# Two causal attentions in one kernel: outputs divided bank by bank, narrow maxima paired, causal cuts moved to GpSimd

### Which function is being tuned?

```python
# first attention: 16 heads of 16 columns, 2 key heads
scores = jnp.einsum('bqkgd,bskd->bkgqs', Qg, K) / scale
causal = jnp.triu(jnp.ones((Tx, Tx), bool), k=1)
scores = jnp.where(causal, -jnp.inf, scores)
attn = jax.nn.softmax(scores, axis=-1)
out = jnp.einsum('bkgqs,bskd->bqkgd', attn, V).reshape(Bx, Tx, C)
...
# second attention: 16 heads of 128 columns, 4 key heads, rotary q and k
scores = jnp.einsum('bqhd,bkhd->bhqk', xq, xk) * scale
scores = scores + causal_add[None, None]
probs = jax.nn.softmax(scores, axis=-1)
attn = jnp.einsum('bhqk,bkhd->bqhd', probs, xv).reshape(B, S, q_size)
```

### What was edited?

First attention: a maxima tile narrower than 512 columns is shared by two heads where both fit (128 and 256 columns), and one reduce serves both; the chunks of the last three groups of heads run interleaved, the longest first; the mask on the keys-by-queries scores is no longer added by matmuls, and GpSimd instead fills zeros into the diagonal block of the probabilities, which the weighted sum now waits for. Second attention: the weighted sum of a unit goes through one output bank and then the other, and VectorE divides each bank as it is finished, the first one unit ahead of the second; the first head's queries and keys arrive in parts of 512, 512 and 1,024 columns instead of two of 1,024, and ScalarE's queue issues its loads after the second part has landed.

```diff
+def max_pieces(j, qt):
+    length = (qt + 1) * P
+    rest = length % SLOT0
+    heads = min(2, SLOT0 // rest) if rest else 0
+    return [(j, qt, h, 1, k0, SLOT0) for k0 in range(0, length - rest, SLOT0) for h in range(QUAD)] \
+        + [(j, qt, h, heads, length - rest, rest) for h in range(QUAD if heads == 1 else heads)]
...
-    chunks = [(g, c) for g in range(QUADS) for c in (range(CHUNKS) if g + 1 < QUADS else range(CHUNKS)[::-1])]
+    chunks = [(0, c) for c in range(CHUNKS)] + [(g, c) for c in range(CHUNKS)[::-1] for g in range(1, QUADS)]
...
+            for u, (j, kt) in enumerate(plan.units):
+                if plan.diagonal(u):
+                    off = (kt - CT * plan.chunks[j][1]) * P
+                    pool.wait_ge(exped, 2 + u * 2 + 2)
+                    block_of = prob[:, u % plan.RING, :, off:off + P]
+                    pool.affine_select(out=block_of, in_=block_of, compare_op=ALU.is_ge, fill=0.0, base=0,
+                                       pattern=[[0, QUAD], [1, P]], channel_multiplier=-1).then_inc(cut, 1)
...
-                dve.tensor_reduce(part[:, qt, h, kc:kc + 1], ring_ps[:, i % BANKS, 0:w], AX.X, ALU.max) \
+                dve.tensor_reduce(part[:, qt, h:h + 2 * heads - 1:2, k0 // SLOT],
+                                  slot_of(i)[:, 0:heads * w].rearrange("p (h w) -> p h w", h=heads), AX.X, ALU.max) \
                    .then_inc(ring_used, 1)
...
-                diagonal = kt >= CT * c
                 for h in range(2):
                     rows = slice(h * HALF, h * HALF + MAX0 + 1)
                     ins = pe.matmul(score_ps[:, pair, h, off:CHUNK], ks[rows, g // 2, kt * P:(kt + 1) * P],
                                     qs[rows, 2 * g + pair, c * CHUNK + off:(c + 1) * CHUNK], start=True,
-                                    stop=not diagonal)
-                if diagonal:
-                    for h in range(2):
-                        ins = masked(score_ps[:, pair, h, off:off + P], h, MASK_KQ)
+                                    stop=True)
...
                 pe.wait_ge(exped, 2 + u * 2 + 2)
+                if plan.diagonal(u):
+                    pe.wait_ge(cut, plan.diagonals_to(u))
...
+    PARTS = ((0, CHUNK, 4), (CHUNK, 2 * CHUNK, 12), (2 * CHUNK, T, None))
...
-    def output_before(cls, u):
-        return next((c for c in range(CHUNKS) if (c + 1) * (c + 2) + cls.LAG == u), None)
+    def outputs_before(cls, h, u):
+
+        at = h * cls.UNITS + u
+        return [(head, c, half) for head in (h - 1, h) for c in range(CHUNKS) for half in range(2)
+                if head >= 0 and head * cls.UNITS + (c + 1) * (c + 2) + cls.LAG - 1 + half == at]
...
-            for at in range(0, T, T // 2):
+            for n, (first, last, tiles) in enumerate(plan.PARTS):
                 for to, head in ((q, 0), (kk, H1)):
-                    sp.dma_start(to[:, 0, 0, at:at + T // 2], a["qk1_scr"][head, :, 0, at:at + T // 2]) \
-                      .then_inc(high_in[at // (T // 2)], 16)
+                    sp.dma_start(to[:, 0, 0, first:last], a["qk1_scr"][head, :, 0, first:last]).then_inc(high_in[n], 16)
...
+            def put_out(h, c, half):
+
+                at, i = slice(2 * half, 2 * half + 2), h * CHUNKS + c
+                dve.wait_ge(weighed, plan.RING + h * PU + (c + 1) * (c + 2) - 1 + half)
+                dve.reciprocal(inv[:, at], o_ps[:, at, D1:VO].rearrange("p t o -> p (t o)")).then_inc(inv_ready, 1)
+                dve.wait_ge(inv_ready, 2 * i + half + 1)
+                if half == 0 and i >= 2:
+                    dve.wait_ge(att_low, i - 1)
+                dve.tensor_tensor(att[:, c % 2, at, :], o_ps[:, at, 0:D1],
+                                  bcast(inv[:, at].rearrange("p (t o) -> p t o", o=1), [P, 2, D1]), ALU.mult) \
                    .then_inc(o_used, 1)
...
         def _(act):
+            act.wait_ge(high_in[1], 32)
             act.dma_start(q[:, 1, :, :], a["qk1_scr"][1, :, :, :]).then_inc(q_in[1], 16)
...
-            def weigh(h, u, s):
+            def weigh(h, u, bank):
...
-                    if kp == 0:
-                        pe.wait_ge(o_used, h * CHUNKS + c + 1)
-                kt = 2 * kp + s
-                vh, vl = v[:, g % 2, kt, 0:VO], v[:, g % 2, kt, VL:VL + D1]
-                for t in range(plan.offset(c, kt) // P, CT):
...
+                if kp == 0:
+                    pe.wait_ge(o_used, 2 * (h * CHUNKS + c) + bank + 1)
+                for s in range(2):
+                    kt = 2 * kp + s
+                    vh, vl = v[:, g % 2, kt, 0:VO], v[:, g % 2, kt, VL:VL + D1]
+                    for t in range(max(2 * bank, plan.offset(c, kt) // P), 2 * bank + 2):
...
             pe.wait_ge(high_in[0], 32)
-            for n in range(plan.FIRST):
+            for n in range(plan.PARTS[0][2]):
                 max_tile(0, n)
             pe.wait_ge(high_in[1], 32)
+            for n in range(plan.PARTS[0][2], plan.FIRST):
+                max_tile(0, n)
+            pe.wait_ge(high_in[2], 32)
```

More of the change, by code:

```diff
@@ L678, in _ @@
                     ins.then_inc(v_done, 1)
+SLOT0 = CHUNK
+def max_pieces(j, qt):
[4 more added lines that the diff above has]
+        + [(j, qt, h, heads, length - rest, rest) for h in range(QUAD if heads == 1 else heads)]
 class Attn0Plan:
-    chunks = [(g, c) for g in range(QUADS) for c in (range(CHUNKS) if g + 1 < QUADS else range(CHUNKS)[::-1])]
+    chunks = [(0, c) for c in range(CHUNKS)] + [(g, c) for c in range(CHUNKS)[::-1] for g in range(1, QUADS)]
     units = [(j, kt) for j, (g, c) in enumerate(chunks) for kt in range(CT * c + CT)]
-    tiles = [(j, CT * c + t, kc, h) for j, (g, c) in enumerate(chunks) for t in range(CT) for kc in range(c + 1)
-             for h in range(QUAD)]
+    SLOT, SLOTS = SLOT0, 3
+    tiles = [piece for j, (g, c) in enumerate(chunks) for t in range(CT) for piece in max_pieces(j, CT * c + t)]
+    MOST = -(-T // SLOT)
     LAG = 2
     RING = 4
-    BANKS = 3
     BEHIND = 4
@@ L697, with diagonal, diagonals_to @@
     starts = [u for u, (j, kt) in enumerate(units) if kt == 0]
-    ends = [n + 1 for n, (j, qt, kc, h) in enumerate(tiles) if (qt % CT, kc, h) == (CT - 1, qt // CT, QUAD - 1)]
+    ends = [n + 1 for n, (one, after) in enumerate(zip(tiles, tiles[1:] + [(len(tiles),)])) if after[0] > one[0]]
     STEPS = len(units) + LAG
+    @classmethod
+    def diagonal(cls, u):
+        j, kt = cls.units[u]
+        return kt >= CT * cls.chunks[j][1]
+    @classmethod
+    def diagonals_to(cls, u):
+        return sum(cls.diagonal(v) for v in range(u + 1))
     @classmethod
@@ L753, in attn0 @@
     ring = plan.ring()
-    UNITS, BANKS = len(plan.units), plan.BANKS
-    LATE = next(n for n, (j, qt, kc, h) in enumerate(plan.tiles) if qt >= TILES // 2)
+    UNITS, SLOT, SLOTS = len(plan.units), plan.SLOT, plan.SLOTS
+    LATE = next(n for n, (j, qt, h, heads, k0, w) in enumerate(plan.tiles) if qt >= TILES // 2)
     IDENT, MASK_QK, MASK_KQ = range(3)
@@ L758, in attn0 @@
         m = Core(nc, stack, "attn0_")
-        part = m.sb("part", [P, TILES, QUAD, CHUNKS])
+        part = m.sb("part", [P, TILES, QUAD, plan.MOST])
         mx = m.sb("mx", [P, P])
@@ L765, in attn0 @@
         score_ps = m.ps("score_ps", [P, 2, 2, CHUNK])
-        ring_ps = m.ps("ring_ps", [P, BANKS, CHUNK])
+        ring_ps = m.ps("ring_ps", [P, SLOTS * SLOT])
         o_ps = m.ps("o_ps", [P, CHUNK])
@@ L774, in attn0 @@
         exped = m.sem("exped")
+        cut = m.sem("cut")
         weighed = m.sem("weighed")
@@ L778, in attn0, with slot_of @@
         block = stack.enter_context(nc.Block())
+        def slot_of(i):
+            return ring_ps[:, i % SLOTS * SLOT:(i % SLOTS + 1) * SLOT]
         @block.gpsimd
@@ L789, in _ @@
             for j, (g, c) in enumerate(plan.chunks):
-                sp.wait_ge(ring_used, BANKS + ring["rows", j] + 1)
+                sp.wait_ge(ring_used, SLOTS + ring["rows", j] + 1)
                 for h in range(QUAD):
@@ L799, in _ @@
         def _(dve):
-            dve.sem_inc(ring_used, BANKS)
+            dve.sem_inc(ring_used, SLOTS)
             dve.wait_ge(part_blank, 2)
             def reduce_max(n):
-                j, qt, kc, h = plan.tiles[n]
+                j, qt, h, heads, k0, w = plan.tiles[n]
                 c = plan.chunks[j][1]
-                w = min(CHUNK, (qt + 1) * P - kc * CHUNK)
                 i = ring["tile", n]
@@ L820, in reduce_max @@
                         dve.wait_ge(ring_done, ring["rows", j - 1] + 1)
-                    dve.wait_ge(ring_used, BANKS + i + 1)
+                    dve.wait_ge(ring_used, SLOTS + i + 1)
                     dve.tensor_reduce(mx[:, 0:QUAD * CT].rearrange("p (h t) -> p t h", t=CT),
-                                      part[:, CT * c:CT * c + CT, :, 0:c + 1], AX.X, ALU.max, negate=True) \
+                                      part[:, CT * c:CT * c + CT, :, 0:-(-(c + 1) * CHUNK // SLOT)], AX.X, ALU.max, negate=True) \
                        .then_inc(mx_ready, 1)
```

(81 more changed lines are left out.)

### Where does the old version spend its time?

One profiled execution on the slowest core, in us unless ns is written; L12 is line 12 of the kernel. 1 busy time (PEld: TensorE's weight loads), 2 busy tenths in 40 slices (PEclk: granted clock), 3 DMA queues, 4 the chain that ended last, 5 costly groups with the idle time before them and its releaser, 6 DMA issues. The chain is left out here.

```text
span 2264.4 us, 44662 instructions
## 1 busy us (share of the span) xinstructions
PE 1980.6 (87%) x17088; PEld 1213.7 (54%) x17088; DVE 1665.9 (74%) x3520; ACT 1139.1 (50%) x1674; POOL 983.9 (43%) x854
## 2 busy tenths in 40 slices
PE   4669999998559979995899999999999999979898
PEld 3323333333445544442566666666666666768555
DVE  6569889984775668885887888878788888612665
ACT  1415666687424422331566666666666666710332
POOL 0000000000204415662587888877788888810132
PEclk8758999999759989996999999999999999989899
DMA  1240000000220003455387686657776674262000
GB/s 50 51 66 1 2 1 2 1 1 9 69 94 1 1 19 112 121 157 139 57 113 76 76 113 76 76 76 108 76 76 75 80 76 57 48 232 85 1 19 19
DMA packets 207235, 142.33 MB, mean 63 GB/s; under 512 B 128428, under 2 KB 181052, under 8 KB 202176
## 3 DMA queue, kind: packets, MB, share of 16 engines
q1 hardware_dynamic: 202768, 137.58, 35.6%
q10 hardware_dynamic: 4272, 2.10, 0.4%
HBM read 76.06 MB, written 46.53 MB: 54 GB/s over the span
## 5 line engine op out<-in xcount | busy, mean ns | idle before, releaser
L1702 POOL TENSOR_TENSOR attn_low<-attn_prob,attn_high 128x1024 f16<-128x1024 f32 (+2 forms) x448 | 604.6, 1369 | 168.0 <-ACT attn_prob L1818 159.5
L1818 ACT ACTIVATE attn_high<-attn_shift 128x1024 f16<-128x1024 f32 (+2 forms) x448 | 320.9, 716 | 321.1 <-DVE attn_shift L1774 252.2
L1870 PE MATMUL attn_o_ps<-attn_v,attn_high 128*128 128x129 f16 x2176 | 390.7, 220 | 36.3 <-DVE attn_att L1745 25.5
L816 DVE TENSOR_REDUCE attn_part<-attn_ring_ps 128x1 f32<-128x512 f32 (+3 forms) x640 | 349.2, 603 | 70.0 <-PE attn_ring_ps L891 56.5
L1871 PE MATMUL attn_o_ps<-attn_v,attn_high 128*128 128x128 f16 x2176 | 391.0, 221 | 1.2 <-issue 1.1
L1872 PE MATMUL attn_o_ps<-attn_v,attn_low 128*128 128x129 f16 x2176 | 390.1, 219 | 0.0
L1731 DVE TENSOR_REDUCE attn_part<-attn_max_ps 128x1 f32<-128x512 f32 x384 | 262.0, 686 | 102.3 <-PE attn_max_ps L1835 90.1
L878 ACT ACTIVATE attn_prob<-attn_score_ps 128x1024 f32<-128x1024 f32 (+3 forms) x320 | 269.5, 897 | 127.9 <-PE attn_score_ps L936 70.1
L1774 DVE TENSOR_TENSOR attn_shift<-attn_score_ps,attn_row 128x1024 f32<-128x1024 f32 (+1 forms) x376 | 304.1, 823 | 23.5 <-PE attn_score_ps L1851 17.8
L1818 ACT ACTIVATE attn_prob<-attn_shift 128x1024 f32<-128x1024 f32 (+2 forms) x448 | 316.2, 706 | 0.0
L1835 PE MATMUL attn_max_ps<-attn_kk,attn_q 128*128 128x512 f16 (+3 forms) x640 | 226.6, 356 | 43.8 <-DMA attn_kk<-qk_scr 15.4
(11 more groups left out here) (214 smaller groups left out, 3204.3 us busy)
## 6 DMA issues: line engine op xcount, KB each, us to landing
qk_scr<-qkv_qk SPq DMA_DIRECT2D x80, 256.0 KB, 2.8
attT_scr<-attn_attT SPq DMA_DIRECT2D x64, 256.0 KB, 2.6
wo_attT<-attT_scr SPq DMA_DIRECT2D x16, 1024.0 KB, 8.1
attn_row<-row_scr SPq DMA_DIRECT2D x62, 256.0 KB, 3.7
attn_q<-qk_scr SPq DMA_DIRECT2D x14, 1024.0 KB, 14.9
v_scr<-qkv_v SPq DMA_DIRECT2D x16, 256.0 KB, 3.2
a_qs<-q_scr SPq DMA_DIRECT2D x12, 256.0 KB, 9.2
f_wqkv_raw<-in_wqkv SPq DMA_DIRECT2D x1, 3072.0 KB, 10.6
```

Source lines behind the costliest of these rows:

```text
L816: dve.tensor_reduce(part[:, qt, h, kc:kc + 1], ring_ps[:, i % BANKS, 0:w], AX.X, ALU.max) \
L1702: ins = pool.tensor_tensor(low[:, u % plan.RING, s, off:CHUNK], prob[:, u % 2, s, off:CHUNK], high[:, u % plan.RING, s, off:CHUNK], ALU.su ...
L1818: ins = act.activation(out, shift[:, u % 2, s, off:CHUNK], ACT.Exp, scale=SCALE)
L1870: pe.matmul(o_ps[:, t, 0:VO], ph, vh, start=start, stop=False, skip_group_check=True)
```

### What were the times without the change?

| | |
|---|---|
| median of the runs before | 2260.91 us |
| profiled execution, its own time | 2266.24 us |
| its span | 2264.4 us |
| TensorE busy (matmul) | 1980.6 us, 87% |
| VectorE busy | 1665.9 us, 74% |
| ScalarE busy | 1139.1 us, 50% |
| GpSimd busy | 983.9 us, 43% |
| granted TensorE clock, mean | 0.929 |

### What was expected?

The prediction took both attentions to keep TensorE nearly full but in lock step with VectorE, whose added work limits the gain. Sum: 2260.9 - 28 (division) - 3 (first keys) - 10 (first attention) = 2220 us; range 2190 to 2252 us.

### What happened to the run time?

Run time went down by 1.5%.

The changed kernel takes 2226.39 us (median; 2220.03 to 2232.57 us) against 2262.16 us of the kernel before beside it: a ratio of 0.9847, 95% interval 0.981 to 0.9885, or 35.8 us less. One of the four executions of the kernel before took 7442.99 us, far outside the other three (2258.17 to 2263.41 us). The profiled execution has a span of 2230.9 us, 33.5 us less than before.

What follows compares the result with a forecast made beforehand.

Steps and rivals of the forecast that it cites:

- TensorE stops for the division at chunk ends: Second attention, 64 chunk ends: TensorE waits before its first output product until VectorE has divided the banks; 49.5 us in 61 waits.
- 28 of the 49.5 us come back as time: Second attention: dividing by bank wins 28 us of the idle weight loads' 49.5; part of the stall moves to the maxima.
- VectorE pays 21 us, and part of it hides: Second attention: split divisions and second reciprocals add 64 x (153 + 177) ns = 21 us; VectorE's 176 us idle hides part.
- VectorE sets the pace throughout: Second attention, way to slower: the 21 us are added, the stall only moves to the maxima; total ends near 2282 us.
- 3 us from the smaller first keys of the second attention: Start of the second attention: smaller first keys take perhaps 3 us from the 15.4 us wait.
- 10 us from the first attention, for the reduces, the rest cancelling out: First attention: pairing 128 reduces into 64 saves 10 us of VectorE; mask matmuls go, short last chunks eat some; 10 us taken.

### Why the time fell by 36 us, and where the forecast of 41 us was off

The forecast was 2220 us: 28 us from the division, 3 us from the first keys, 10 us from the first attention. Measured were 2226.39 us against 2262.16 us, a ratio of 0.9847 (0.981 to 0.9885). The main cause is that TensorE no longer stands before the output banks: with the bank-by-bank division of the second attention's outputs alone the kernel of before took 2245.72 us, 18.4 us less than its runs beside it (ratio 0.9915, 0.9894 to 0.9936). Most of the rest is the first attention, 13.4 us in the trace. The forecast's total came out closer than its parts: it counted on some 11 us too much from the division and 2 us too much from the first keys, and on some 3 us too little from the first attention. That they partly cancel is luck.

**TensorE stops for the division at chunk ends: held.** The profile had given the 49.5 us of idle weight loads ahead of the second attention's output products to "issue", and the forecast put them down to VectorE's division. The matmuls behind these loads name it, before and after (their ends are modelled):

```profile
PE attn_o_ps L1870 <- DVE attn_att L1745: 25.5, 53, 3.1
```

```profile
PE attn_o_ps L1907 <- DVE attn_att L1782: 8.4, 7, 2.1
```

Of the loads' 49.5 us 9.7 us in 7 waits are left. With both banks divided at once again, and the products left bank by bank, 47.6 us came back and the kernel took 2251.42 us, 25 us more than the changed kernel; so the overlap is what gains, and not the order of the products. The Trainium skill, in "PSUM — Partial Sum Buffer", section "PSUM bank collisions raise a hardware error", says that two engines must not be in one bank and partition quadrant at once. The split follows that border: two banks, each handed over whole; no run here tried another border.

**28 of the 49.5 us come back as time: the step that was off.** The second attention took 17.4 us less in the trace of the changed kernel (11.6 to 19.5 us over four profiles of kernels that share its second attention), and the whole kernel 18.4 us less with the division alone. The idle time of the weight loads fell by 34.8 us at the output products (77.9 to 43.1) and grew by 12.1 us at the maxima (96.9 to 109.0), and by some 7 us at other lines. The forecast had the mechanism (part of the stall moves to the maxima) and took the part too small: 35 to 37% of the 49.5 us showed as time, where it had counted on 57%. It also sized the stop by the idle loads alone; the matmuls' own wait for the division was 25.5 us, less than the 28 us that it hoped to gain. Their modelled ends can hide a part of the stop, so neither row is its exact size.

**VectorE pays 21 us, and part of it hides: held for the price, half settled for the effect.** By its rows a split output costs 312 ns more, 20 us in all; VectorE's busy time in the stage rose by 8.6 us, and why by less was not isolated. With 126 reciprocals left out of the changed kernel, 19 us of VectorE's time, 5.6 us showed in the trace and 7.7 us in the median of the runs (2218.73 us), whose interval overlaps the changed kernel's. So neither "VectorE sets the pace throughout", the forecast's way to slower, nor "its work is free" holds. What holds the other waits at the maxima (103.8 us of idle loads in that run, with VectorE idle for 176 of 925 us) wasn't isolated; that TensorE and VectorE take turns over two maxima banks would fit, and is only argued.

**3 us from the smaller first keys of the second attention: too high.** The wait for the first keys fell from 15.4 to 10.6 us, but the first score then waited 1.7 us for keys, and a later maxima product, which waited 5.4 us before, waited 7.4 us. From the last product of the stage ahead of it to that maxima product it is 32.1 us in the kernel before and 31.2 us in the changed one: 0.9 us.

**10 us from the first attention, for the reduces, the rest cancelling out: the size too low, the split wrong.** The stage gained 13.4 us in the profiles, and 14.4 us over its last twelve chunks, where the clock was nearly full in both kernels. Pairing was to save 10 us of VectorE's time; its busy time in the stage fell by 6.7 us. Still, with one head in each narrow tile again the twelve chunks took 8.4 us more, for 3.8 us more of VectorE's busy time. With the masks added by matmuls again they took 3.0 us more, and the last eleven 4.5 us more: a gain that the forecast let cancel out. It had the new order as a cost, for the three short chunks at its end. These did not show it: after VectorE's last maxima the stage ran 19.0 us to its end in the changed kernel, 18.9 us with the old order put back, and 17.7 us in the kernel before. Whether the order gains is open: with the old order the twelve chunks took 3.5 us more, but 2.2 us more of VectorE's work fell into them. The cut on GpSimd, 637 ns each, made the products wait once by their own rows, for 0.3 us:

```profile
PE attn_o_ps L986 <- POOL attn_prob L817: 0.3, 1, 0.3
```

The weight loads ahead of these products were idle 26.1 us over the twelve chunks, against 23.2 us with the masks by matmul and no cut, so up to some 3 us of waiting may stand under "issue" there.

### What carries over to other kernels?

When an engine waits for a result buffer to be drained, drain it in the pieces in which the work finishes, and price both sides: what the split adds on the draining engine, and which of the two engines' other meeting points will take up the freed time. Read the stop from the matmuls' rows as well as from the weight loads'. In this kernel, where TensorE and VectorE wait for each other at other places too, 17 to 18 of 49.5 us of idle loads came back as time. Moving a cheap mask to an idle engine paid 3 to 4.5 us here, with its consumer two units behind and next to no waits for it.

### What did the runs show of the hardware?

The first attention of the changed kernel, the same instructions, took 419.9 us in one profile and 410.6 us in that of the kernel whose second attention divides both banks at once. The stretches from its start, in the changed kernel and then in the other (busy us of PE, PEld, DVE, ACT and POOL; the granted clock stands third from the end, 1.00 being 2.4 GHz):

```profile
130.40:155.40 25.00, 24.31 (x120) 10.27 (x120) 23.50 (x45) 1.28 (x1) 0.00 (x0) 0.50 0.42 45
155.40:180.40 25.00, 24.56 (x126) 8.07 (x126) 20.71 (x37) 11.82 (x15) 2.55 (x4) 0.50 0.01 1
180.40:205.40 25.00, 22.84 (x158) 7.24 (x154) 21.86 (x39) 11.01 (x14) 2.55 (x4) 0.87 0.00 1
```

```profile
132.40:157.00 24.60, 24.15 (x120) 10.27 (x120) 23.11 (x44) 0.91 (x1) 0.00 (x0) 0.50 0.44 46
157.00:182.00 25.00, 23.28 (x136) 7.94 (x135) 22.30 (x40) 12.09 (x16) 2.54 (x4) 0.69 0.01 1
182.00:207.00 25.00, 22.78 (x167) 6.95 (x167) 24.10 (x44) 13.54 (x17) 2.54 (x4) 1.00 0.00 1
```

The granted clock is at its lower level, 1.2 GHz, for the first 50 us in the one and rises to 2.4 GHz sooner in the other, with TensorE busy for 22.8 to 24.6 us of each stretch in both. The stages differ by 9.3 us, more than any one part of the change was worth there; over the stage's last eleven chunks, where the clock was nearly full, three profiles of the same instructions agree within 0.06 us. The Trainium skill, in "TensorE: Matmul & The Clock Gate", section "What's actually happening", has the throttled state as the default and activity as what releases it; the trace agrees that the stage begins at the lower level, but there a TensorE busy by these rows stayed at it for 50 us.
